# Linear attention: a new order of the work on three engines within a step

**Profile.** One profiled execution on the slowest core, in us unless ns is written; L12 is line 12 of the kernel. 1 busy time (PEld: TensorE's weight loads), 2 busy tenths in 40 slices (PEclk: granted clock), 3 DMA queues, 4 the chain that ended last, 5 costly groups with the idle time before them and its releaser, 6 DMA issues.

```text
span 1290.4 us, 32081 instructions
## 1 busy us (share of the span) xinstructions
PE 1151.3 (89%) x10554; PEld 949.4 (74%) x10554; DVE 980.8 (76%) x2499; ACT 780.4 (60%) x2324; POOL 563.2 (44%) x719
## 2 busy tenths in 40 slices
PE   3888885798989779999999999999999976999997
PEld 2555554788888757777777777777777755999997
DVE  6688885588888666777778777778787745888885
ACT  2455552222222169988888988889898874444442
POOL 2777764445444544444444544445444412011112
PEclk9899997799999989999999999999999987999999
DMA  9000000000000000000000000000000000000000
GB/s 284 5 2 0 0 1 2 1 2 1 1 0 0 1 1 2 1 2 2 2 2 0 0 0 0 0 0 0 0 0 1 2 1 1 6 12 12 8 12 18
DMA packets 14303, 12.32 MB, mean 10 GB/s; under 512 B 1778, under 2 KB 12564, under 8 KB 13972
## 3 DMA queue, kind: packets, MB, share of 16 engines
q1 hardware_dynamic: 14228, 11.34, 2.8%
HBM read 9.24 MB, written 2.10 MB: 9 GB/s over the span
## 4 chain that ended last, share of the span: by engine, by line
PE 45%; DVE 19%; issue 13%; POOL 4%; ACT 2%; DVEq 1%; POOLq 0%; ACTq 0%
PE bank L170 10%; PE bank L955 10%; PE bank L1049 9%; PE bank L1062 5%; PE bank L1020 5%; DVE work L1035 4%; PE bank L819 3%; POOL rstd L344 2%; DVE stat L277 2%; DVE work L1215 2%; DVE work L1207 2%; DVE yn L293 1%; PE bank L774 1%; POOL X L349 1%; DVE fh_hi L1176 1%
## 5 line engine op out<-in xcount | busy, mean ns | idle before, releaser
L972 ACT ACTIVATE work<-bank,work 128x256 f32<-128x256 f32 x512 | 236.0, 473 | 67.1 <-DVE work L964 66.5
L964 DVE TENSOR_REDUCE work<-bank 128x2 f32<-128x512 f32 x256 | 164.2, 684 | 119.6 <-PE bank L955 119.6
L986 POOL TENSOR_TENSOR work<-work 128x512 f32<-128x512 f32 x64 | 66.7, 1042 | 291.3 <-DVE work L980 291.3
L938 POOL TENSOR_TENSOR work<-work 128x512 f32<-128x512 f32 x128 | 164.2, 1283 | 30.8 <-DVE work L930 20.5
L992 ACT ACTIVATE work<-work 128x256 f32<-128x256 f32 x384 | 161.7, 510 | 0.0
L1020 PE MATMUL bank<-ident,work 128*128 128x128 f32 x1024 | 142.2, 281 | 4.9 <-POOL work L986 1.6
L1020 PEld LDWEIGHTS bank<-ident,work 128*128 128x128 f32 x1024 | 113.3, 143 | 36.9 <-issue 24.8
L819 PE MATMUL bank<-WrT,moe_work 128*128 128x128 f32 x1024 | 138.6, 279 | 0.7 <-POOL moe_work L796 0.7
L342 POOL TENSOR_SCALAR ve<-mv 128x2 f32<-128x2 f32 x128 | 28.8, 225 | 243.4 <-DVE mv L282 243.4
L955 PE MATMUL bank<-work 32*128 32x256 f32 x2048 | 131.0, 393 | 3.5 <-DVE work L930 1.7
L1049 PE MATMUL bank<-work 128*64 128x256 f32 x1024 | 127.2, 390 | 6.9 <-DVE work L1035 6.9
(11 more groups left out here) (176 smaller groups left out, 2916.3 us busy)
## 6 DMA issues: line engine op xcount, KB each, us to landing
X<-in_x SPq DMA_DIRECT2D x4, 512.0 KB, 5.9
wF<-in_L_ffn_h_w SPq DMA_DIRECT2D x2, 1024.0 KB, 9.7
out<-X SPq DMA_DIRECT2D x16, 128.0 KB, 1.8
w_qkv<-in_L_attn_w_qkv SPq DMA_DIRECT2D x1, 1536.0 KB, 9.3
WrT<-in_L_ffn_Wr SPq DMA_DIRECT2D x1, 1024.0 KB, 4.9
w_out<-in_L_attn_w_out SPq DMA_DIRECT2D x1, 512.0 KB, 10.5
wF<-in_L_ffn_w_w SPq DMA_DIRECT2D x2, 256.0 KB, 8.5
rope_sin<-in_rope_sin SPq DMA_DIRECT2D x1, 256.0 KB, 3.2
```

The source lines that it names most:

```text
L938: nc.gpsimd.tensor_tensor((QT if kind == "q" else KT)[:, p, a, :], rc[:, ru % 2, :], rs_[:, ru % 2, :], ALU.add).then_inc(c_rope, 1)
L964: nc.vector.tensor_reduce(nmax[:, QUAD * a + j, :], SB_[j][:, :].rearrange("p (t k) -> p t k", t=T), AX.X, ALU.max, negate=True).then_inc( ...
L972: ins = nc.scalar.activation(pr[:, a % 2, j, t, :], SB_[j][:, t * LEN:(t + 1) * LEN], ACT.Exp, bias=nmax[:, h, t:t + 1], accum_out=psum_[: ...
```

**Timings so far.**

| quantity | before |
| --- | --- |
| median of 3 runs | 1292.22 us (1291.72 to 1292.61) |
| the profiled execution's own time | 1292.3 us |
| its span in the profile | 1290.4 us |
| TensorE matmul busy | 1151.3 us (89%) |
| VectorE busy | 980.8 us (76%) |
| ScalarE busy | 780.4 us (60%) |
| GpSimd busy | 563.2 us (44%) |

**Task.**

```python
q = (elu(q) + 1.0) * scale
k = elu(k) + 1.0
# over chunks, with a running state S and a running sum Z
attn = einsum('bhld,bhmd->bhlm', qi, ki) * causal
num = einsum('bhlm,bhme->bhle', attn, vi) + einsum('bhld,bhde->bhle', qi, S)
den = attn.sum(-1) + einsum('bhld,bhd->bhl', qi, Z)
...
out = (num / maximum(den, 1e-06)) @ W_out.T
x = x + layernorm(linear_attention(layernorm(x)))
```

**Patch.** The same instructions, in another order on three engines. On VectorE the first half of the next sequence's features (the clamp of `QKB`) moves to the head of the step, and the second half (the sum with the exponential) to just behind the first three masks. On ScalarE the exponential goes to the head of the step, the copy of V straight behind the first mask, the four block copies of q ahead of the second mask, and the copy of the turned k ahead of the copy of the sums. On TensorE V follows the first scores at once; the output product moves from behind the first scores to between the norm's turn and the turn back of the sums; the turn of k comes before the product for q and k, and the state product before the turn back. Waits move with them: V no longer waits for the copy of the norm's turn, the norm's turn waits for the copy of V, and the turn of the output waits for the copy of the norm's turn in every step.

```diff
--- before.py
+++ after.py
@@ -428,7 +428,6 @@
             pe.wait_ge(x_ready[LA], i + 1)
             pe.wait_ge(a_va, reached(i))
             pe.wait_ge(a_state, reached(i - 1))
-            pe.wait_ge(n_xnT[1], reached(i - 3))
             for t in range(T):
                 ins = nc.tensor.matmul(TB[:, t * E:(t + 1) * E], xT[:, p, t * P:(t + 1) * P],
                                        la_qkv[:, 2 * E:3 * E], start=True, stop=True)
@@ -1435,6 +1434,8 @@
 
             def la_step(i, p):
                 more, live = not i_is(i, SEQS - 1, SEQS), not i_is(i, SEQS)
+                if more:
+                    la_feat_vector(dve, i + 1, 1 - p, 0)
                 if not i_is(i, 0):
                     la_state_vector(dve, i - 1)
                     la_divide_vector(dve, i - 1, 0)
@@ -1443,16 +1444,14 @@
                 if live:
                     for g in range(1, LA_GROUPS):
                         la_mask_vector(dve, i, 0, g)
+                if more:
+                    la_feat_vector(dve, i + 1, 1 - p, 1)
                 if not i_is(i, 0, 1):
                     run_piece(1, n1, 0, i - LA_LAG, p)
-                if more:
-                    la_feat_vector(dve, i + 1, 1 - p, 0)
                 if not i_is(i, 0):
                     la_divide_vector(dve, i - 1, 1)
                 if not i_is(i, 0, 1):
                     run_piece(1, n1, 1, i - LA_LAG, p)
-                if more:
-                    la_feat_vector(dve, i + 1, 1 - p, 1)
                 if live:
                     for g in range(1, LA_GROUPS):
                         la_mask_vector(dve, i, 1, g)
@@ -1600,24 +1599,25 @@
 
             def la_step(i, p):
                 more, live = not i_is(i, SEQS - 1, SEQS), not i_is(i, SEQS)
+                if more:
+                    la_exp_scalar(act, i + 1)
                 if live:
                     la_mask_scalar(act, i, 0)
+                if more:
+                    la_v_scalar(act, i + 1, 1 - p)
                 if not i_is(i, 0):
                     la_sums_scalar(act, i - 1, 1)
                 if not i_is(i, 0, 1, 2):
                     norm_scalar(act, 1, i - LA_TURN_LAG, TB[:, 0:LEN])
                 if more:
-                    la_v_scalar(act, i + 1, 1 - p)
-                    la_exp_scalar(act, i + 1)
+                    la_blocks_scalar(act, i + 1, 1 - p)
                 if live:
                     la_mask_scalar(act, i, 1)
                 if not i_is(i, 0):
                     la_turn_scalar(act, i - 1)
-                if more:
-                    la_blocks_scalar(act, i + 1, 1 - p)
                 if live:
+                    la_ktok_scalar(act, i)
                     la_sums_scalar(act, i, 0)
-                    la_ktok_scalar(act, i)
                 if not i_is(i, 0, 1, 2):
                     ffn_excess_scalar(act, i - LA_LAG - 1, 1 - p)
             over_sequences(act, la_step, 4)
@@ -1726,31 +1726,31 @@
                 more, live = not i_is(i, SEQS - 1, SEQS), not i_is(i, SEQS)
                 if live:
                     la_scores_tensor(pe, i, p, 0)
-                if not i_is(i, 0, 1):
-                    la_out_tensor(pe, i - 2)
+                if more:
+                    la_v_tensor(pe, i + 1, 1 - p)
                 if not i_is(i, 0):
                     la_sums_tensor(pe, i - 1, 1 - p, 1)
                 if not i_is(i, 0, 1, 2):
+                    pe.wait_ge(a_va, at_most_all(i + 2))
                     pe.wait_ge(a_state, i)
                     norm_tensor(pe, 1, i - LA_TURN_LAG, TB)
-                if more:
-                    la_v_tensor(pe, i + 1, 1 - p)
+                if not i_is(i, 0, 1):
+                    la_out_tensor(pe, i - 2)
                 if not i_is(i, 0):
                     la_back_tensor(pe, i - 1, 1)
                 if live:
                     la_scores_tensor(pe, i, p, 1)
-                if i_is(i, SEQS - 1, SEQS):
-                    pe.wait_ge(n_xnT[1], i - LA_TURN_LAG + 1)
                 if not i_is(i, 0):
+                    pe.wait_ge(n_xnT[1], reached(i - LA_TURN_LAG + 1))
                     la_turn_tensor(pe, i - 1)
                 if live:
                     la_sums_tensor(pe, i, p, 0)
+                    la_ktok_tensor(pe, i, p)
                 if not i_is(i, SEQS - 2, SEQS - 1, SEQS):
                     la_qk_tensor(pe, i + 2, p)
                 if live:
-                    la_ktok_tensor(pe, i, p)
+                    la_state_tensor(pe, i, p)
                     la_back_tensor(pe, i, 0)
-                    la_state_tensor(pe, i, p)
             over_sequences(pe, la_step, 4)
```

**Effect.** Change in run time: -0.24%.

| quantity | before | after |
| --- | --- | --- |
| median of 15 runs each, timed together | 1291.72 us | 1288.69 us |
| ratio | | 0.9976 (95%: 0.9966 to 0.9986) |
| profiled execution's own time | 1292.3 us | 1288.0 us |
| its span | 1290.4 us | 1286.2 us |
| two steps of the linear attention | 22.16 us | 21.78 us |

What follows compares the result with a forecast made beforehand. TensorE was taken to bound the linear attention, VectorE close behind: 1.43 us of waits less 0.6 returning saves 0.8 a step, 13 steps 10.4 us, 1292.2 to 1281.8, say 1282 us; 8 in 10 between 1275.5 and 1289.

Steps and rivals of the forecast that it cites:

- the sum: Linear attention: 11.10 us a step less 1.43 of TensorE waits, 0.6 coming back, so about 10.3; 13 steps save 10.4 us.
- A step of 10.3 us: Linear attention: forecast length of a step after the change, from 11.10 us, saving 0.8 us.
- TensorE sets the pace with VectorE close behind: Linear attention before the change: TensorE busy 27.71 of 32 us, VectorE 26.39, both losing time to the engines' order.
- The two waits of TensorE: Linear attention, each step: 0.71 us before V and 0.72 before the turn back, 1.43 us, both aimed at by the change.
- V runs where nothing holds its bank: TensorE in the linear attention: V's new place was to remove its 0.71 us wait for the norm's turn's copy.
- the output product covers the copy before the second turn back: TensorE in the linear attention: the moved output product was to fill the wait for that copy; no separate size given.
- I estimate that 0.6 us of the 1.43 come back as such waits: Linear attention, each step: waits on VectorE's and ScalarE's order return 0.6 us, leaving 0.8 saved.
- the forecast 10.4: Linear attention: 13 steps in the full pattern, each saving 0.8 us, give 10.4 us.
- The first and last steps, counted as nothing: Linear attention: the first steps and the drain were taken to add nothing to the 13 steps' saving.
- VectorE's wait for rstd: VectorE in the linear attention: moving the clamp from between statistics and division leaves it waiting; part of the 0.6 us.
- the block copies ahead of the copy of the turned output: ScalarE in the linear attention: four block copies now stand before the turn's copy; part of the 0.6 us.
- The way to the other side: Linear attention: clamp and block copies delay the loop beyond TensorE's gain; steps grow 0.3 us, 1296 us; slower given 0.06.

**Why the prediction was right in direction and wrong in size.**

The prediction was 1282 us, 10 us less than before; measured were 1288.69 us, 3.0 us less. The direction came out; the size did not, because a wait that the new order makes was not in the sum.

**The main cause of the small gain.** On TensorE the change put the output product behind the norm's turn (the transposes of the next part's normalised rows), which shares a PSUM bank with V and now waits for ScalarE's copy of V. That copy cannot start before the second half of the previous sequence's sums, since it overwrites the buffer that they read: ScalarE stood ready for it 2.1 us a step. Through the output product, this reached VectorE, whose statistics of that product waited 0.65 and 0.24 us in two neighbouring steps, where they had not waited before. VectorE's clamp (the first half of the next sequence's features), new at the head of the step, stood in the same ring of waits: from the clamp over the division, the sums, V's copy, the norm's turn and the output product back to VectorE's statistics. With the output product put ahead of the norm's turn, and nothing else altered, the kernel took 1282.8 us and 10.36 us a step instead of 10.89; with the clamp behind the first division instead, 1283.8 us and 10.32; with both, 1283.4 us and 10.27, hardly more than with one, as the two cut one and the same ring. A step of 10.3 us is what had been forecast: with the one wait taken away, the sum comes out, which does not show that each of its other terms is right.

**What bounds the stage: right only in part.** It was said that TensorE sets the pace with VectorE close behind. In the changed kernel neither does so alone: the pace is that of a ring through VectorE, TensorE, ScalarE and GpSimd, while in a 32 us window TensorE is busy 27.9 us and VectorE 27.4. With the output product ahead of the norm's turn they are busy 30.2 and 28.8 us, nearer to what was said.

**The two waits of TensorE: right that they go, wrong that the places stay free.** The 0.71 us before V (for the copy of the norm's turn) and the 0.72 us before the turn back of the sums did go. But the step "V runs where nothing holds its bank" failed, and the step "the output product covers the copy before the second turn back" held only at a price that the sum put at nothing. V's bank was still held by VectorE's mask of the state product, which the clamp had pushed back by 0.61 us (128.44 - 127.83): V waited 0.41 and 0.99 us in two neighbouring steps. And the norm's turn, behind V in the same bank, waited 0.57 and 0.73 us for V's copy, with the output product behind it: that product covered the copy of the sums, but came late itself, and VectorE waited for it. This second failure is the one that cost the time, for with the output product ahead of the norm's turn V still waited 0.41 and 0.56 us in neighbouring steps, and a step took 10.36 us. Per step the two new waits are 1.23 of the 1.43 us saved. The trace shows V's matmuls starting only after a mask that reads other columns of their bank. The Trainium skill, "PSUM — Partial Sum Buffer", section "Terms", states that two engines on the same bank and quadrant at once end in a collision error; the waits in the code keep them apart, and no run here shows such an error.

**The term that was mis-sized:** "I estimate that 0.6 us of the 1.43 come back as such waits". Of the 1.43 us of TensorE's waits, 1.23 came back, so a step saved 0.19 us and not 0.8; 13 x 0.19 = 2.5 us against the forecast 10.4. The first and last steps, counted as nothing, gave some 0.7 us more. TensorE's waits are the balance of a step and not its cause: with the clamp moved, the norm's turn waited as long as in the changed kernel, and a step took 10.32 us. The estimate named VectorE's wait for rstd, GpSimd's inverse deviation (it came: 0.54 us a step), and the block copies ahead of the copy of the turned output (not seen: that copy started at 135.21 us, as the turn, 134.76 to 135.17 us, had just ended). What it lacked was the buffer that V's copy waits for, in plain sight in the copy's own wait on the sums, and what stands behind that copy.

**The way to the other side** (that the clamp ahead of the state and the early block copies of q delay the loop by more than TensorE gains) had a true part: the clamp does delay the loop, and moving it alone gave 0.57 us a step. It did not outweigh the gain. No run moved the block copies alone, so their price stays open. With all the features put back to their old places on VectorE and ScalarE, and TensorE's new order kept, the kernel took 1303.2 us, slower than before: the trace shows VectorE standing up to 1.95 us for the output product, and the late block copies holding the copy of the turned k.

**What to carry to other kernels.**

A wait that is filled on one engine is only gained if what is moved there doesn't wait itself: follow each moved instruction to all of its releasers, the buffer that it overwrites and the bank that it shares among them, before its old wait is counted as saved. In a loop over engines with fixed orders, find the ring whose length is the step; two moves that cut one ring need not add up, as 0.53 and 0.57 us a step made 0.62 here. And a wait that stands unchanged while the step gets shorter, as that of the norm's turn did when the clamp was moved (3.7 us in six steps in both kernels), is not a cost by itself: what matters is who waits behind it.

**What the runs showed of the hardware.**

The loop covers two steps. In the changed kernel, once in two steps VectorE's first instruction of a step came after 0.40 us of "issue", time in which it waited for nothing that the profile shows; steps there were 10.59 and 11.19 us long in turn (125.69, 136.28, 147.47). The kernel before had steps of 11.06 and 11.10 us, with 0.79 and 0.69 us of VectorE's waiting for the state product at their heads. A reading that fits is that the loop's turn hardly showed while the first instruction had to wait anyway; no run tests it. It is not the whole of the alternation: the two instructions that write the normalised rows (L322) took 0.75 and 1.24 us in turn in the changed kernel, and 0.62 and 1.19 us before.
